# A token mixer's recurrent stage: from the eighth step on, ScalarE makes the key and query exponentials unit by unit

## The diff under test

For steps with index 7 and above, key and query are handled in a new way. Key: VectorE takes the negated maximum of each unit one step earlier (`key_minima`), the subtraction is gone, and ScalarE runs 12 exponentials of 32 elements, each with the negated maximum as bias and the sum accumulated (`accum_out`). Query: ScalarE first copies the state to `hs`, VectorE takes the negated maximum from there, ScalarE runs 12 such exponentials in place of the one, into SBUF, and later copies them to `query2`. That copy stands behind the first half of `pre(t + 2)`, and behind up to five update chunks of VectorE. VectorE does update chunks 3 and 4 before it waits for the copy; `keys` sums only half of its row, and the sum over `query2` is gone.

```diff
@@ -156,6 +156,9 @@
         exp_qk = fast("exp_qk", [P, UNITS, 2 * DH])
         beta = [fast(f"beta{i}", [P, 2, UNITS]) for i in range(2)]
         top = fast("top", [P, UNITS])
+        soft_sum = fast("soft_sum", [P, UNITS])
+        rk_low = fast("rk_low", [P, UNITS])
+        rk_sum = [fast(f"rk_sum{i}", [P, UNITS]) for i in range(2)]
         ksum = fast("ksum", [P, BOTH])
         qsum = fast("qsum", [P, BOTH])
         hs = [fast(f"hs{i}", [P, UNITS, DH]) for i in range(2)]
@@ -270,6 +273,8 @@
         GATE_BANKS = (MASK_BANK, TURN_BANK)
         O_BANKS = (2, 3, 2, 3, 6, 7)
         LATE_TURN = 4
+        KEY_BY_UNIT = 7
+        QUERY_BY_UNIT = 7
         KNOWN = TILES - 3
         X4_BANKS, FY_BANK = (0, 2), 4
         WCOL_BANKS = (1, 2)
@@ -729,11 +734,11 @@
             for ch in range(CHUNKS):
                 gelus(ch)
 
-            def pre(t):
+            def pre(t, halves=(0, 1)):
 
                 kt = KK[:, t, HALF_ROW:ROW].rearrange("p (u d) -> p u d", d=DH)
                 ut = UU[:, t, :].rearrange("p (c u d) -> p u c d", c=2, d=DH)
-                for i in range(2):
+                for i in halves:
                     if t == 0 and i == 1:
                         summed_rows(CHUNKS - 1)
                     act.wait_ge(proj_ready, 2 * t + i + 1)
@@ -748,13 +753,21 @@
                     wait(act, values_ready, t - 1)
                     act.activation(bs(beta[t % 2][:, :, :].rearrange("p c u -> p u c"), i), units[:, :, :, 160:162], ACT.Exp, scale=-1.0)\
                        .then_inc(raw_ready, 1)
-                act.wait_ge(raw_ready, 10 * t + 10)
-                act.activation(beta[t % 2][:, :, :], beta[t % 2][:, :, :], ACT.Copy, bias=1.0).then_inc(beta_exp, 1)
+                if 1 in halves:
+                    act.wait_ge(raw_ready, 10 * t + 10)
+                    act.activation(beta[t % 2][:, :, :], beta[t % 2][:, :, :], ACT.Copy, bias=1.0).then_inc(beta_exp, 1)
 
             def rk_softmax(t):
                 act.wait_ge(rk_in, t + 1)
                 kt = KK[:, t, HALF_ROW:ROW]
-                act.activation(kt, kt, ACT.Exp).then_inc(rk_exp, 1)
+                if t < KEY_BY_UNIT:
+                    act.activation(kt, kt, ACT.Exp).then_inc(rk_exp, 1)
+                    return
+                wait(act, ksum_ready, t - 1)
+                for u in range(UNITS):
+                    ku = kt[:, DH * u:DH * u + DH]
+                    last = act.activation(ku, ku, ACT.Exp, bias=rk_low[:, u:u + 1], accum_out=rk_sum[t % 2][:, u:u + 1])
+                last.then_inc(rk_exp, 1)
 
             def transposed_state(t):
                 act.wait_ge(hsT_ready, t + 1)
@@ -807,15 +820,30 @@
             rk_softmax(0)
             pre(1)
             for t in range(IMAGES):
-                if t:
+                if t >= QUERY_BY_UNIT:
+                    state_out(t - 1)
+                    act.wait_ge(soft_in, t)
+                    act.wait_ge(hs_ready, t)
+                    for u in range(UNITS):
+                        act.activation(QE2[:, u, :], hs[(t - 1) % 2][:, u, :], ACT.Exp, bias=top[:, u:u + 1],
+                                       accum_out=soft_sum[:, u:u + 1]).then_inc(unit_exp, 1)
+                elif t:
                     act.wait_ge(soft_in, t)
                     act.activation(query2, QE2[:, :, :].rearrange("p (g u) d -> p g (u d)", g=3), ACT.Exp).then_inc(soft_exp, 1)
                     state_out(t - 1)
-                if t + 1 < IMAGES:
+                if t + 1 < min(IMAGES, KEY_BY_UNIT):
                     rk_softmax(t + 1)
                 if t:
                     transposed_state(t - 1)
-                if t + 2 < IMAGES:
+                if t >= QUERY_BY_UNIT:
+                    if t + 2 < IMAGES:
+                        pre(t + 2, (0,))
+                    act.wait_ge(prod_ready, sums_before(t, False) + min(5, update_chunks(t)))
+                    act.wait_ge(unit_exp, UNITS * (t - QUERY_BY_UNIT + 1))
+                    act.activation(query2, QE2[:, :, :].rearrange("p (g u) d -> p g (u d)", g=3), ACT.Copy).then_inc(soft_exp, 1)
+                    if t + 2 < IMAGES:
+                        pre(t + 2, (1,))
+                elif t + 2 < IMAGES:
                     pre(t + 2)
                 if t == IMAGES - 1:
                     deviations(0, KNOWN)
@@ -827,6 +855,8 @@
                     rows_out(t - 1)
                 if t and t % 2 == 0:
                     tile_statistics(t // 2 - 1)
+                if KEY_BY_UNIT <= t + 2 < IMAGES:
+                    rk_softmax(t + 2)
             act.wait_ge(rstd4_ready, 1)
             norm4(0, KNOWN)
             state_out(IMAGES - 1)
@@ -1660,10 +1690,18 @@
                 dve.wait_ge(raw_ready, 10 * t + 6)
                 kt = KK[:, t, :].rearrange("p (c u d) -> p c u d", c=2, d=DH)
                 rk, bt = kt[:, 1, :, :], beta[t % 2]
-                st.then(dve.tensor_reduce(rk_top, rk, axis=AXL.X, op=ALU.max))
-                dve.tensor_tensor(rk, rk, rk_top.unsqueeze(2).to_broadcast([P, UNITS, DH]), ALU.subtract).then_inc(rk_in, 1)
+                if t < KEY_BY_UNIT:
+                    st.then(dve.tensor_reduce(rk_top, rk, axis=AXL.X, op=ALU.max))
+                    dve.tensor_tensor(rk, rk, rk_top.unsqueeze(2).to_broadcast([P, UNITS, DH]), ALU.subtract).then_inc(rk_in, 1)
                 dve.wait_ge(beta_exp, t + 1)
                 dve.reciprocal(bt[:, :, :], bt[:, :, :]).then_inc(beta_ready, 1)
+
+            def key_minima(t):
+
+                dve.wait_ge(raw_ready, 10 * t + 6)
+                wait(dve, rk_exp, t)
+                rk = KK[:, t, HALF_ROW:ROW].rearrange("p (u d) -> p u d", d=DH)
+                dve.tensor_reduce(rk_low[:, :], rk, axis=AXL.X, op=ALU.max, negate=True).then_inc(rk_in, 1)
 
             def keys(t):
 
@@ -1674,8 +1712,13 @@
                 dve.sem_inc(pre_used, 1)
                 dve.wait_ge(vec, st.n)
                 kt = KK[:, t, :].rearrange("p (r d) -> p r d", d=DH)
-                st.then(dve.tensor_reduce(ksum[:, :], kt, axis=AXL.X, op=ALU.add))
-                dve.reciprocal(ksum[:, :], ksum[:, :]).then_inc(ksum_ready, 1)
+                if t < KEY_BY_UNIT:
+                    st.then(dve.tensor_reduce(ksum[:, :], kt, axis=AXL.X, op=ALU.add))
+                    dve.reciprocal(ksum[:, :], ksum[:, :]).then_inc(ksum_ready, 1)
+                else:
+                    st.count(dve.reciprocal(ksum[:, UNITS:BOTH], rk_sum[t % 2][:, :]))
+                    st.then(dve.tensor_reduce(ksum[:, 0:UNITS], kt[:, 0:UNITS, :], axis=AXL.X, op=ALU.add))
+                    dve.reciprocal(ksum[:, 0:UNITS], ksum[:, 0:UNITS]).then_inc(ksum_ready, 1)
 
             def by_width(a):
                 return a.rearrange("p t (r d) -> p t r d", d=DH)
@@ -1734,6 +1777,10 @@
 
             def soft(t):
 
+                if t + 1 >= QUERY_BY_UNIT:
+                    dve.wait_ge(hs_ready, t + 1)
+                    dve.tensor_reduce(top[:, :], hs[t % 2][:, :, :], axis=AXL.X, op=ALU.max, negate=True).then_inc(soft_in, 1)
+                    return
                 dve.wait_ge(summed, sums_before(t + 1, False))
                 wait(dve, old_summed, olds_before(t + 1))
                 st.then(dve.tensor_reduce(top[:, :], state, axis=AXL.X, op=ALU.max))
@@ -1767,9 +1814,11 @@
                     soft(t - 1)
                 else:
                     st.count(dve.memset(query2, 1.0))
-                st.count(dve.tensor_reduce(qsum[:, 0:UNITS], QE1[t % 2][:, :, :], axis=AXL.X, op=ALU.add))
-                if t:
-                    dve.wait_ge(soft_exp, t)
+                by_unit = t >= QUERY_BY_UNIT
+                if not by_unit:
+                    st.count(dve.tensor_reduce(qsum[:, 0:UNITS], QE1[t % 2][:, :, :], axis=AXL.X, op=ALU.add))
+                    if t:
+                        dve.wait_ge(soft_exp, t)
                 update_chunk(t, 2)
                 if t == 1:
                     last_centred()
@@ -1780,15 +1829,24 @@
                 sums = st.n
                 if more:
                     keys(t + 1)
-                if t:
-                    dve.wait_ge(hs_ready, t)
-                dve.wait_ge(vec, sums)
-                dve.sem_inc(queries_summed, 1)
-                st.then(dve.tensor_reduce(qsum[:, UNITS:BOTH].rearrange("p (g u) -> p g u", g=3),
-                                          query2.rearrange("p g (u d) -> p g u d", d=DH), axis=AXL.X, op=ALU.add))
-                st.count(dve.reciprocal(qsum[:, :], qsum[:, :]))
+                if by_unit:
+                    update_chunk(t, 3)
+                    update_chunk(t, 4)
+                    st.then(dve.tensor_reduce(qsum[:, 0:UNITS], QE1[t % 2][:, :, :], axis=AXL.X, op=ALU.add))
+                    dve.sem_inc(queries_summed, 1)
+                    st.count(dve.reciprocal(qsum[:, 0:UNITS], qsum[:, 0:UNITS]))
+                    dve.wait_ge(soft_exp, t)
+                    st.count(dve.reciprocal(qsum[:, UNITS:BOTH], soft_sum[:, :]))
```

(14 more changed lines are left out.)

## What the kernel has to compute

```python
q, k, v, rk, rv, beta, rbeta = jnp.split(qkv, [DH, 2 * DH, 3 * DH, 4 * DH, 5 * DH, 5 * DH + 1], axis=-1)
q = sum_norm(elu_p1(q))
k = sum_norm(elu_p1(k))
rk = jax.nn.softmax(rk, axis=-1)
...
def rec_step(carry, inp):
    R, h = carry
    zt, kt, vt, bt = inp
    q_rec = jax.nn.softmax(h, axis=-1)
    v_old = jnp.einsum('bhij,bhj->bhi', R, kt)
    R = R + (bt * (vt - v_old))[..., :, None] * kt[..., None, :]
    h = zt + jnp.einsum('bhij,bhj->bhi', R, q_rec)
    return ((R, h), h)
```

## Where the time went without the edit

| | before |
|---|---|
| time, median of 3 runs | 936.82 us (933.66 to 939.12) |
| the profiled execution's own time | 935.89 us |
| its span | 933.6 us |
| PE busy | 796.9 us (85%) |
| DVE busy | 734.7 us (79%) |
| POOL busy | 583.9 us (63%) |
| ACT busy | 300.7 us (32%) |
| the chain that ended last, largest lines | PE L879 11%, POOL L529 7%, DVE L1727, L1730, L1733 and L1708 4% each |
| step index 10 of the loop, VectorE's L1739 to the next step's | 582.26 to 624.53 us |

### Profiler output for the unedited kernel

How to read it: one execution, slowest core, us unless ns; L and a number is a source line. 1 busy time by engine, 2 the same in 40 slices (tenths; PEclk the granted TensorE clock), 3 DMA queues, 4 the chain that set the end, 5 groups by cost and what they waited for, 6 DMA issues and landing times.

```text
span 933.6 us, 11074 instructions
## 1 busy us (share of the span) xinstructions
PE 796.9 (85%) x3744; PEld 481.4 (52%) x3744; DVE 734.7 (79%) x1138; ACT 300.7 (32%) x1010; POOL 583.9 (63%) x431
## 2 busy tenths in 40 slices
PE   4989999989998788889999988898978969788577
PEld 4977777764443244445455444454544535444255
DVE  2446777765553579779999899999999998979938
ACT  0135676654444444222321320302030200100354
POOL 2000222223345549989899899998999999883501
PEclk9999999999998587988889898989999989799788
DMA  9600000000000000000000000000000000000001
GB/s 150 93 1 1 1 2 1 1 1 2 1 1 0 1 0 0 1 1 1 1 0 1 0 1 0 1 0 1 0 1 0 1 0 1 1 0 1 0 1 35
DMA packets 17689, 7.10 MB, mean 8 GB/s; under 512 B 10108, under 2 KB 17478, under 8 KB 17638
## 3 DMA queue, kind: packets, MB, share of 16 engines
q1 hardware_dynamic: 10982, 3.95, 2.7%
q10 hardware_dynamic: 6400, 2.41, 1.7%
q0 software_dynamic: 256, 0.08, 0.2%
HBM read 5.64 MB, written 0.79 MB: 7 GB/s over the span
## 4 chain that ended last, share of the span: by engine, by line
DVE 26%; POOL 13%; PE 11%; issue 7%; ACT 3%; DVEq 0%; POOLq 0%; ACTq 0%
PE ps L879 11%; POOL prod L529 7%; DVE prod L1727 4%; DVE ps L1730 4%; DVE ps L1733 4%; POOL xn L556 4%; DVE prod L1708 4%; DVE ps L1687 2%; DVE over L1840 1%; POOL prod L537 1%; DVE ksum L1677 1%; POOL xn L546 1%; DVE QE L1740 1%; DVE prod L1715 1%; DVE half L1749 1%
## 5 line engine op out<-in xcount | busy, mean ns | idle before, releaser
L879 PE MATMUL ps<-prod,ident 128*128 128x384 f32 x696 | 269.6, 541 | 76.7 <-DVE prod L1708 64.9
L879 PEld LDWEIGHTS ps<-prod,ident 128*128 128x128 f32 x696 | 142.1, 211 | 201.1 <-issue 90.1
L529 POOL TENSOR_TENSOR prod<-keys 128x2304 f32<-128x2304 f32 (+2 forms) x45 | 203.3, 4530 | 1.2
L1708 DVE TENSOR_TENSOR prod<-values,ps 128x1536 f32<-128x1536 f32 (+1 forms) x92 | 146.8, 1606 | 12.3 <-ACT values L824 5.3
L537 POOL TENSOR_TENSOR prod<-keys,QE 128x1536 f32<-128x1536 f32 (+3 forms) x40 | 117.8, 2956 | 7.2 <-DVE ps L1730 7.2
L879 PE MATMUL ps<-xn,ident 128*128 128x384 f32 x304 | 114.6, 531 | 1.7 <-POOL xn L556 1.7
L1687 DVE TENSOR_REDUCE ps<-prod 128x72 f32<-128x2304 f32 (+2 forms) x45 | 102.8, 2289 | 8.9 <-POOL prod L529 8.8
L667 ACT ACTIVATE probs<-ps,negmax 128x192 f32<-128x192 f32 x192 | 78.2, 421 | 47.6 <-DVE negmax L1460 47.4
L879 PEld LDWEIGHTS ps<-xn,ident 128*128 128x128 f32 x304 | 62.6, 209 | 56.8 <-issue 21.8
L879 PE MATMUL ps<-slowT,xT 64*128 64x486 f32 (+3 forms) x224 | 77.7, 604 | 15.0 <-ACT beta L749 15.0
L812 ACT ACTIVATE ps<-QE 128x384 f32<-128x384 f32 x15 | 7.4, 495 | 246.1 <-DVE QE L1740 246.1
(11 more groups left out here) (231 smaller groups left out, 1322.0 us busy)
## 6 DMA issues: line engine op xcount, KB each, us to landing
pixels<-in_x_dram ACTq DMA_DIRECT2D x24, 64.0 KB, 9.0
pixels<-in_x_dram SPq DMA_DIRECT2D x24, 64.0 KB, 8.4
out_dram<-h SPq DMA_DIRECT2D x3, 192.0 KB, 2.3
W_raw<-in_L_ffn_W_dram SPq DMA_DIRECT2D x2, 256.0 KB, 9.6
h<-in_txt_dram ACTq DMA_DIRECT2D x2, 128.0 KB, 8.4
h<-in_txt_dram ACTq DMA_DIRECT2D x1, 256.0 KB, 12.2
W_sb<-in_L_ffn_W_dram SPq DMA_DIRECT2D x1, 256.0 KB, 11.2
tokW_raw<-in_L_tok_W_dram SPq DMA_DIRECT2D x1, 192.0 KB, 3.5
```

What stands on the lines that cost most here:

```text
L529: pool.tensor_tensor(GRAM_ROWS[m % 2][:, 0:n, :], KK[:, 3 * c:3 * c + n, :], by_unit(KK[:, t, :], n), ALU.mult).then_inc(gram_prod, 1)
L879: return pe.matmul(o, lhsT, rhs, start=start, stop=stop)
L1708: dve.tensor_tensor(by_width(SUM_ROWS[m % 3][:, 0:n, :]), by_width(UU[:, first:first + n, :]), over_width(weights[:, first:first + n, :]), ...
```

## A guess before measuring

VectorE was taken to set the late steps' length, with its coefficient products delayed by the late `query2` release. Losses of 20, 10 and 2 us sum to 32 us, less a few for GpSimd waits: 965 us, range 948 to 975.

## Measured

New time over old: 1.0365, so slower.

The changed kernel took 971.69 us in the median (969.78 to 972.77, 4 runs), the kernel before, run beside it, 937.97 us (933.66 to 939.34, 4 runs). The ratio is 1.0365, with a 95% interval of 1.0326 to 1.0405: slower by 33.7 us. Ratios are taken from fast runs alone (four of the 19 runs of the kernel before that stand beside the experiments are slow ones), so a ratio isn't exactly the quotient of the two medians. The profiled execution has a span of 968.0 us.

The account below looks back on a forecast made before the run.

Parts of the forecast that it names:

- What bounds the step: In late steps VectorE runs almost without a gap; what delays its coefficient products, which read `query2`, delays the rest.
- The new release: ScalarE's copy to `query2`, behind the first half of `pre`, ends about 594.1; the products start 5.0 us later in index 10.
- VectorE's savings: Two subtractions, the `query2` sum and half the key sum: about 1.6 us a step, 14 us over nine, if nothing came later.
- The way to a faster kernel: TensorE reaches the projection some 6 us sooner, the copy is never waited for: 923 us; faster by over 0.5%: 0.08.
- Index 10 to 13: The late release of `query2` makes each of these steps 5 us longer, 20 us together.
- Index 7 to 9: TensorE waits for update chunk 2, which comes about 2 us earlier, so the loss is 3.4 us each, 10 us.
- Index 14 and 15: These steps have no `pre` and lose about 1 us each to the transposes, 2 us together.
- taken off the sum of 32 us: A few us off the summed loss, for waits on GpSimd that may shrink.

## Looking back

### Why the prediction was right, and where steps of it failed

**The main cause.** The change moved the release of the query exponentials behind the first half of the projection of step t + 2 in ScalarE's program, and TensorE delivers that half only after 7.90 us of update sums, the transposes and 1.90 us of projection (in the step with index 10). VectorE waited 45.4 us for it in nine steps (up to 7.7 us in one), and the kernel became 33.7 us slower. With nothing changed but the place in ScalarE's program of the copy that releases them, the kernel took 936.75 us with the copy right behind the exponentials and 948.02 us with it between the transposed state and the projection, where the changed kernel took 971.69 us.

**What bounds the step.** The prediction said that VectorE runs almost without a gap in the late steps, and that what delays its coefficient products delays the step. The traces agree. From the maximum of the state in the step with index 7 to that in index 15, called the stage here, VectorE was busy 342.91 of 364.03 us before. In the changed kernel the products started later in each of the eight steps between, by 5.2 to 6.4 us in index 7 to 13 and 1.8 us in index 14, and the stage was 34.1 us longer.

**The new release.** For index 10 the release of the query exponentials was put 5.0 us behind the old start of the products, with a new wait of VectorE of some 6 us. In the changed kernel that wait was 6.18 us, the products started 12.1 us behind the maximum and not 6.9, so 5.2 us later, and the interval from this maximum to the next grew by 5.8 us.

**VectorE's savings.** The prediction took them as lost in the new wait, and they were: VectorE's busy time fell by 15.3 us and the kernel was no faster for it. It also priced them at 14 us if nothing came later. As work that is near: the savings it names add up to about 2.1 us a step and not to its 1.6, but new reciprocals take part of them back, and VectorE's instructions in index 10 sum to 1.7 us less. As time it failed. With the copy right behind the exponentials VectorE worked 13.9 us less in the stage than before, and the stage was 2.4 us shorter, the time the same (ratio 1.0002). The part that failed is the query's. With the key alone handled unit by unit VectorE worked 6.7 us less, the stage was 5.5 us shorter, and the kernel took 930.23 us. The query on top, its copy first, took another 7.2 us of work from VectorE, and the kernel took 936.75 us. Why those 7.2 us bring nothing is not shown. GpSimd was busy 341.05 us of the stage before and 343.57 with the copy first, nearly its whole length, so it leaves little room below; that is an argument and no run tested it.

**The way to a faster kernel.** It wanted TensorE at the projection some 6 us sooner in every step. That did not come: in index 10 TensorE's row of sums started 0.93 us ahead of the maximum before, and 0.84 us ahead of it in the changed kernel. Its 923 us also counted all 14 us of VectorE's work as time, which the kernel with the copy first speaks against.

**The sizes.** Index 10 to 13 were put at 20 us and measured 19.2 us. Index 7 to 9 were put at 3.4 us each, 10 us, because TensorE was said to wait for update chunk 2 there, which comes earlier after the change; they measured 5.0, 3.4 and 5.8 us, 14.1 together. The reason was wrong: in the trace of before, TensorE is in one unbroken row of sums in index 7 (6.61 us) and 8 (7.90 us), and only in index 9 did it stand for chunk 2, 0.76 us. There was nothing else to relieve, and the products came 5.4, 6.4 and 5.8 us later there, no less than the 5.2 us of index 10. That index 8 grew by 3.4 us only, as forecast, is luck: a later wait of VectorE for GpSimd in that step fell from 3.7 to 1.1 us. Index 14 and 15 were put at 2 us; the interval of 14 grew by 0.8 us, and the part behind the maximum of 15 by 2.1 us. About 4 us were taken off the sum of 32 us for shorter waits on GpSimd. VectorE's waits for it in the stage fell by 1.4 us, from 9.5 to 8.1 us, and the measured intervals have that in them already. The forecast of 965 us lies 6.7 us below the measured time, mostly for the 4 us too few in index 7 to 9 and the 4 us taken off.

**The unit-by-unit form.** The prediction gave the twelve short exponentials no price. For the loss that was right: ScalarE's busy time rose from 300.7 to 364.1 us, and with the copy right behind the exponentials the kernel is as fast as before. With the form for the key alone it took 930.23 us, ratio 0.9927 (0.989 to 0.9964): there it is a gain, where ScalarE idles and no release stands behind another engine's work. With the form for the query alone, its copy behind the projection, it took 977.2 us. But for the query the form is not shown to be free: it added 6.5 us to the 930.23 us of the key alone even with its copy first.

### What to carry to other kernels

Before work is moved to an idle engine, read what its program waits for ahead of the instruction that releases the others: an engine that is 32% busy can still release late, because it runs in order and stands in waits. Follow that wait back to the engine that ends it, and see whether it is itself in a row of work without a gap. And do not price a saving of work as time where two engines are each 94% busy: here 13.9 us less work on one of them, 4%, made the stage 2.4 us shorter, under 1%. Test such a change by halves, as the two halves can differ: one alone gained 0.7%, and with the other added that gain was gone.

### What the runs showed of the hardware

A short exponential with a bias from memory and an accumulated sum costs more than half of one that is twelve times as long: 128x32 took 307 ns, where 128x384 without bias and sum took 495 ns. The read of the sum is an instruction of its own, 187 ns, and the two overlap so that a pair starts every 0.305 us. Twelve such pairs took 3.77 us for the 384 elements a partition that one exponential had done in 0.49 us. By "ScalarE: Activation LUTs" in the Trainium skill, section "What ACT_TABLE_LOAD costs", an ACTIVATE with a pointer as bias takes about 280 ns + 0.833 ns per element, which makes 307 ns for 32 elements as an estimate; the measured 307 ns agrees.

TensorE's mean granted clock in the stage, as a share of 2.4 GHz, was 0.91 before, 0.89 in the changed kernel, 0.92 with the copy first and 0.94 with the key alone. Its waits for VectorE's products in the stage were 49.3, 85.8, 51.2 and 54.8 us in the same order, so the lowest clock goes with the longest waits, but the highest not with the shortest. In the row of 24 sums in index 10 the granted clock was 1.00, the level of 2.4 GHz, before and in the changed kernel, and the row took 7.90 us in both, so the clock explains none of the new wait there.
